# Ten of the feature attention's first sixteen row maxima made in the tail of the differential attention

**Trace summary.** One profiled execution on the slowest core, in us unless ns is written; L12 is line 12 of the kernel. 1 busy time (PEld: TensorE's weight loads), 2 busy tenths in 40 slices (PEclk: granted clock), 3 DMA queues, 4 the chain that ended last, 5 costly groups with the idle time before them and its releaser, 6 DMA issues. The chain is left out here.

```text
span 1330.7 us, 27523 instructions
## 1 busy us (share of the span) xinstructions
PE 1215.3 (91%) x9976; PEld 963.9 (72%) x9976; DVE 958.9 (72%) x1862; ACT 709.2 (53%) x1475; POOL 454.5 (34%) x537
## 2 busy tenths in 40 slices
PE   4999988988888779798899999999997999999998
PEld 3677764444444557697677878788786899999998
DVE  5899986888887376887567778677775668555555
ACT  2778763777778546000466565656653463333332
POOL 1444642354553224565552423323240301112210
PEclk8999997999999988899999999999999999999999
DMA  5111161133231210000400000000000300000001
GB/s 173 36 36 37 46 147 32 41 80 95 77 94 35 55 60 0 1 0 13 135 9 4 4 8 4 8 4 8 4 1 9 87 25 25 25 25 25 1 1 64
DMA packets 58660, 51.04 MB, mean 38 GB/s; under 512 B 9064, under 2 KB 50888, under 8 KB 58184
## 3 DMA queue, kind: packets, MB, share of 16 engines
q1 hardware_dynamic: 58574, 49.88, 13.4%
HBM read 37.93 MB, written 11.53 MB: 37 GB/s over the span
## 5 line engine op out<-in xcount | busy, mean ns | idle before, releaser
L842 DVE TENSOR_REDUCE fa_neg_max<-psum 128x2 f32<-128x512 f32 x256 | 163.6, 685 | 35.6 <-PE psum L1015 34.7
L901 ACT ACTIVATE fa_probs<-psum 128x1024 f32<-128x1024 f32 x128 | 130.3, 1020 | 45.5 <-PE psum L1020 44.9
L1872 PE MATMUL psum<-mo_xT_high,mo_w_high 128*128 128x256 f32 x512 | 145.2, 284 | 3.0 <-DVE mo_xT_low L2706 2.8
L1872 PE MATMUL psum<-mo_xT_low,mo_w_high 128*128 128x256 f32 x512 | 144.9, 283 | 0.0
L1872 PE MATMUL psum<-mo_xT_high,mo_w_low 128*128 128x256 f32 x512 | 144.2, 282 | 0.0
L2538 ACT ACTIVATE mo_silu<-psum 128x256 f32<-128x256 f32 x128 | 49.0, 384 | 155.0 <-PE psum L1872 155.0
L2672 DVE TENSOR_TENSOR mo_mid<-mo_silu,psum 128x256 f32<-128x256 f32 x128 | 53.6, 419 | 92.8 <-ACT mo_silu L2538 92.7
L1015 PE MATMUL psum<-stacks_k_stack,stacks_q_stack 48*128 48x256 bf16 x512 | 93.5, 287 | 16.7 <-DVE fa_neg_max L842 7.7
L2008 POOL TENSOR_TENSOR ga_probs<-ga_probs,ga_top 128x1024 f32<-128x1024 f32 x16 | 30.5, 1905 | 203.6 <-DVE ga_top L2162 203.6
L1872 PEld LDWEIGHTS psum<-mo_xT_high,mo_w_high 128*128 128x128 f32 x512 | 97.0, 189 | 3.4 <-DVE mo_xT_low L2706 3.0
L1872 PEld LDWEIGHTS psum<-mo_xT_low,mo_w_high 128*128 128x128 f32 x512 | 97.2, 190 | 0.0
(11 more groups left out here) (434 smaller groups left out, 3548.0 us busy)
## 6 DMA issues: line engine op xcount, KB each, us to landing
k_parts<-da_k_parts SPq DMA_DIRECT2D x96, 64.0 KB, 2.0
stacks_k_stack<-k_parts SPq DMA_DIRECT2D x32, 192.0 KB
q_parts<-stacks_parts SPq DMA_DIRECT2D x48, 64.0 KB, 2.0
stacks_q_stack<-q_parts SPq DMA_DIRECT2D x32, 96.0 KB
x<-in_x SPq DMA_DIRECT2D x4, 512.0 KB, 7.7
da_context<-in_ctx SPq DMA_DIRECT2D x4, 512.0 KB, 7.9
stacks_q_stack<-q_parts SPq DMA_DIRECT2D x32, 64.0 KB
fa_context<-in_ctx SPq DMA_DIRECT2D x16, 128.0 KB, 2.2
```

The costliest lines, as they stand in the source:

```text
L842: nc.vector.tensor_reduce(neg_max[:, b, :, head_at(h)], ps[:, h % 2, :].rearrange("p (q k) -> p q k", q=2), AX.X, ALU.max, negate=True).th ...
L901: nc.scalar.activation(probs[:, g].rearrange("p h k q -> p h (k q)"), ps[:, 2 + 2 * (g % 2):4 + 2 * (g % 2), :], ACT.Exp).then_inc(exp_don ...
L1872: done = nc.tensor.matmul(out, lhsT[i], rhs[j], start=start and k == 0, stop=stop and k == 2)
```

**Old kernel.**

| what | value |
|---|---|
| time, median of 3 (lowest, highest) | 1336.93 us (1335.71, 1339.19) |
| profiled execution, own time / span | 1332.79 / 1330.7 us |
| mean granted TensorE clock | 0.974 |
| busy share PE, DVE, ACT, POOL | 91%, 72%, 53%, 34% |
| last differential turn 15 starts (PE L629) | 197.74 us |
| last row statistics of the differential attention (DVE L581) | 210.50 us |
| first work of the feature attention (SP L795) | 212.42 us |
| load of fa_w_out issued (SP L796) | 212.84 us |
| first score product of the feature attention (PE L1015) | 213.30 us |
| first split of maxima (POOL L980 to L986), start to end | 219.28 to 220.40 us |
| fa_values cleared (POOL L957), start, duration | 212.71, 3.52 us |
| last maximum of tile 0 ends (DVE L842) | 225.38 us |
| granted clock over 180:213, 213:219, 219:235, 235:245 us | 1.00, 0.60, 0.50, 0.85 |

**Reference program.**

```python
x = x + _L0_attn_ref(_layernorm(x), Wq, Wk, Wv, Wo, lam_q1, lam_k1, lam_q2, lam_k2, g)   # differential attention
x = x + _L0_xattn_ref(_layernorm(x), ctx_2048, ctx_2048, W)                              # feature attention
...                                                                                      # four more sublayers

def _L0_xattn_ref(q, k, v, W):          # attention between the 256 features, over 8 channels of a head
    qh = q.reshape(Bq, H, D, Tq)        # H = 8, D = 8, Tq = 256
    kh, vh = k.reshape(Bq, H, D, Tk), v.reshape(Bq, H, D, Tk)
    a = jnp.einsum('bhdq,bhdk->bhqk', qh, kh) * SCALE
    p = jax.nn.softmax(a, axis=-1)      # needs the maximum of each row of a
    y = jnp.einsum('bhqk,bhdk->bhdq', p, vh).reshape(Bq, Cq, Tq)
    return jax.nn.selu(jnp.einsum('oc,bct->bot', W, y))
```

**Patch.** Ten of the sixteen maxima of tile 0 are made in turns 15 and 16 of the differential attention: PE makes the scores in bank 4 or 5 in turn, DVE reduces them into a tile that now belongs to both sublayers. The semaphore of the first tile's stack load is its own. In the feature attention both counts of the maxima start at ten, turn -1 leaves out the ten, and the clearing of the values on POOL stands behind the first split of maxima.

```diff
+EARLY_MAXIMA = 10
...
+        self.neg_max = sb("neg_max", [P, 2, 2, C_HEADS])                      # in FeatureStacks
...
+    def largest(self, core, bank, slot, b, h, q):
+        lane = slice(LANE * (h % LANES), LANE * (h % LANES) + MAX_ROW)
+        return core.nc.tensor.matmul(core.psum[:, bank, q * E:(q + 1) * E], self.q_stack[lane, slot, b, h // LANES, q * P:(q + 1) * P],
+                                     self.k_stack[lane, slot, b, h // LANES, :], start=True, stop=True)
+
+    def take_maximum(self, core, bank, b, h):
+        return core.nc.vector.tensor_reduce(self.neg_max[:, b, :, head_at(h)], core.psum[:, bank, :].rearrange("p (q k) -> p q k", q=2),
+                                            AX.X, ALU.max, negate=True)
...
 # differential attention, SyncE
-                stacks.load_q(sp, n, n, stacked)
-                stacks.load_k(sp, n, n, stacked)
+                stacks.load_q(sp, n, n, stacked if n else first_stacked)
+                stacks.load_k(sp, n, n, stacked if n else first_stacked)
...
 # differential attention, VectorE
+            def early_maxima(first, last):
+                for n in range(first, last):
+                    dve.wait_ge(early_scored, n + 1)
+                    stacks.take_maximum(core, 4 + n % 2, n // C_HEADS, n % C_HEADS).then_inc(early_taken, 1)
...
                 if valid(t - 1):
                     dve.wait_ge(squares_ready, t)
                     nc.vector.tensor_reduce(square_sum[:], by_head(squares[:]), AX.X, ALU.add).then_inc(square_sums, 1)
+                if at(t, TILES - 1):
+                    early_maxima(0, 3)
+                if at(t, TILES):
+                    early_maxima(6, 7)
                 if valid(t + 1):
                     maxima(1)
...
                     nc.vector.tensor_tensor(by_head(scaled[:]), by_head(attn[:]), rms_inv[:, :, None].to_broadcast([P, D_HEADS, D_DV]),
                                             ALU.mult).then_inc(scaled_ready, 1)
+                if at(t, TILES - 1):
+                    early_maxima(3, 6)
+                if at(t, TILES):
+                    early_maxima(7, EARLY_MAXIMA)
...
             pipeline(dve, turn)
             dve.wait_ge(stats_done, TILES)
+            dve.wait_ge(early_taken, EARLY_MAXIMA)
...
 # differential attention, TensorE
+            def early_scores(first, last):
+                if first == 0:
+                    pe.wait_ge(first_stacked, 16 * (LANES + LANES * PARTS))
+                    pe.wait_ge(shifted[1], TILES)
+                    pe.wait_ge(ones_loaded, 16 * LANES)
+                for n in range(first, last):
+                    if n >= 2:
+                        pe.wait_ge(early_taken, n - 1)
+                    for q in range(2):
+                        done = stacks.largest(core, 4 + n % 2, 0, n // C_HEADS, n % C_HEADS, q)
+                    done.then_inc(early_scored, 1)
...
                     score(1)
+                if at(t, TILES - 1):
+                    early_scores(0, 2)
                 if valid(t):
                     turn_probs(1)
...
                         done.then_inc(heads_psum, 1)
+                if at(t, TILES - 1):
+                    early_scores(2, 4)
                 if valid(t - 1):
                     if at(t, TILES):
+                        early_scores(6, 8)
                         keep_clock(core, 3, 10)
                     pe.wait_ge(scaled_ready, t)
...
                     done.then_inc(attnT_psum, 1)
+                if at(t, TILES):
+                    early_scores(8, EARLY_MAXIMA)
...
                     done.then_inc(heads_rows, 1)
+                if at(t, TILES - 1):
+                    early_scores(4, 6)
                 if valid(t - 1):
                     pe.wait_ge(attnT_ready, t)
...
 # feature attention, VectorE
+            dve.sem_inc(max_taken, EARLY_MAXIMA)
+
             def maximum(tile, b, h):
+                if isinstance(tile, int) and 16 * tile + 8 * b + h < EARLY_MAXIMA:
+                    return
                 dve.wait_ge(max_scored, 16 * tile + (8 * b + h + 1))
...
 # feature attention, GpSimd
                 if isinstance(t, int) and t == -1:
                     pool.sem_inc(split_done, 1)
+                if valid(t + 1):
+                    split_max(t + 1, 0)
+                if isinstance(t, int) and t == -1:
                     clear_values()
-                if valid(t + 1):
-                    split_max(t + 1, 0)
...
 # feature attention, TensorE
+            pe.sem_inc(max_scored, EARLY_MAXIMA)
...
-                        if valid(t + 1):
+                        early = isinstance(t, int) and 16 * (t + 1) + 8 * b + h < EARLY_MAXIMA
+                        if valid(t + 1) and not early:
                             if (b, h) == (0, 0) and started(t + 1, RING):
                                 pe.wait_ge(stacked[ring(1)], LOADS * rounds(1))
-                            if not isinstance(t, int) or 8 * b + h >= 2 or t + 1:
-                                pe.wait_ge(max_taken, 16 * (t + 1) + (8 * b + h - 1))
+                            pe.wait_ge(max_taken, 16 * (t + 1) + (8 * b + h - 1))
...
                         for half in range(2):
-                            if valid(t + 1):
-                                taken = largest(ring(1), b, h, half)
+                            if valid(t + 1) and not early:
+                                taken = stacks.largest(core, h % 2, ring(1), b, h, half)
```

More of the change, by code:

```diff
@@ L274, in differential_attention @@
         first_offset = sem("first_offset")
+        first_stacked, early_scored, early_taken = sem("first_stacked"), sem("early_scored"), sem("early_taken")
         LOADS = 7 * 16
@@ L340, in _ @@
             sp.wait_ge(projection_loaded, 32)
-            sp.wait_ge(stacked, 16 * (LANES + LANES * PARTS) * RING)
+            sp.wait_ge(first_stacked, 16 * (LANES + LANES * PARTS))
+            sp.wait_ge(stacked, 16 * (LANES + LANES * PARTS) * (RING - 1))
             sp.wait_ge(k_stored, 16 * TERMS * TILES)
@@ L745, in feature_attention @@
         values = sb("values", [P, RING, 2, 2 * C_HEADS, V_COLS])
-        neg_max = sb("neg_max", [P, 2, 2, C_HEADS])
+        neg_max = stacks.neg_max
         max_rest = sb("max_rest", [P, 2, 2, C_HEADS])
@@ L838, in _ @@
             nc.vector.memset(slope[:], SELU_SCALE * SELU_ALPHA).then_inc(consts_set, 1)
+            dve.sem_inc(max_taken, EARLY_MAXIMA)
             def maximum(tile, b, h):
+                if isinstance(tile, int) and 16 * tile + 8 * b + h < EARLY_MAXIMA:
+                    return
                 dve.wait_ge(max_scored, 16 * tile + (8 * b + h + 1))
-                nc.vector.tensor_reduce(neg_max[:, b, :, head_at(h)], ps[:, h % 2, :].rearrange("p (q k) -> p q k", q=2),
-                                        AX.X, ALU.max, negate=True).then_inc(max_taken, 1)
+                stacks.take_maximum(core, h % 2, b, h).then_inc(max_taken, 1)
             def row_stats(tile):
@@ L992, in turn @@
                     pool.sem_inc(split_done, 1)
-                    clear_values()
                 if valid(t + 1):
                     split_max(t + 1, 0)
+                if isinstance(t, int) and t == -1:
+                    clear_values()
                 if valid(t - 1):
```

**Estimate beforehand.** The prediction took the seam of the two attentions to be bound by a chain, with no engine full. Prologue gain and tail cost, -6.1 + 3.4 = -2.7 us, took 1336.9 to 1334.2 us, range 1330.5 to 1338.0.

**Outcome.** Run time stayed within half a per cent, down by 0.32%.

| what | before | after |
|---|---|---|
| time, median of 20 (lowest, highest) | 1334.49 us (1328.70, 1339.19) | 1329.68 us (1327.07, 1336.33) |
| ratio after to before, 95% interval | | 0.9968 (0.9954 to 0.9982), so 4.3 us less (2.4 to 6.1) |
| the same change timed again (12 and 23 runs) | 1332.77 us | 1330.29 us, ratio 0.9985 (0.9965 to 1.0006) |
| profiled execution, own time / span | 1332.79 / 1330.7 us | 1335.50 / 1333.4 us |
| first turn of the probabilities in turn 15 (PE L629, after: L668) | 197.74 us | 199.43 us |

The change makes the kernel a little faster. The profiled execution of the changed kernel took 1335.50 us, 5.8 us more than its median, so the two spans say nothing of the change, and the seam, the place where the first sublayer ends and the second begins, has to be read by itself.

The account below looks back on a forecast made before the run.

Parts of the forecast that it names:

- The gain of the prologue: Feature attention's prologue: ten maxima (6.9 us of DVE) leave, the turn of the maxima comes earlier; gain about 6.1 us.
- the six maxima left and the norm's 0.8 us: Feature attention's prologue, before turn 0: this DVE work was claimed to fit into 5.6 us.
- The cost of the tail: Last turns of the differential attention: reciprocal 3.3 us later, last four maxima hidden or filling idle time; cost about 3.4 us.
- The clock: Danger case: the granted clock's fall comes into the tail itself, some 5 us are lost there, for 1339 us.
- All behind is shifted alone: Everything behind the seam was claimed only to shift in time, since a barrier ends each sublayer.
- the sum's base: Whole kernel: the time before the change, taken as 1336.9 us, from which 2.7 us were subtracted to give 1334.2 us.
- Within 0.3%: Whole kernel: time within 0.3% of before, chance 0.63; faster by over 0.3% had 0.27, slower by over 0.3% 0.10.

Follow-up runs that it names:

- the tail's half alone: Changed kernel, but the feature attention again makes all sixteen maxima and clears its values first; -0.4 us (-2.4 to +1.6) against the kernel before.

**Why the prediction was near in its difference and wrong in its time.**

**The main cause of the outcome** is the difference of two lengths at the seam, which makes up 2.4 us of it. The prologue of the feature attention, from the last row statistics of the differential attention to the first score product of turn 0, went from 14.5 to 9.1 us; the last two turns of the differential attention went from 12.8 to 15.7 us. With each half of the change alone, the traces show -5.37 us and +2.96 us, which is the -2.4 us of both together. The whole change was 4.3 us faster (2.4 to 6.1) in twenty runs and 2.0 us (-0.8 to 4.7) when it was timed again. With the prologue's half alone (the ten maxima set to zeros and the tail left as it was), the kernel was 8.4 us faster (6.4 to 10.4), more than its seam gives; the clock, below, has a part in that.

**The gain of the prologue** was said to be 6.1 us: PE turns the first maxima into rows 1.8 us after the first score product instead of 7.9, and turn 0 starts 3.8 us behind that, released by the transfer of the rows. It was 5.4 us. The turn of the maxima did come early, at 1.3 us, but the transfer did not release turn 0, which came 4.9 us behind the turn, released by DVE's maxima. The claim that the six maxima left and the norm's 0.8 us fit beside the transfer missed a collision: fa_mean, an operation of the norm on 128x16 elements, took 1.83 us beside GpSimd's clearing of the values, which the change had moved to that moment, and four maxima came behind it. With the norm's moments computed before the clearing, fa_mean took 0.17 us, the transfer released turn 0 again, and the prologue took 8.2 us, 0.9 us less. The Trainium skill, SBUF — State Buffer, Who interferes with whom, says that a DVE operation in a mode that uses both of its ports and a GpSimd operation exclude one another for a whole instruction, that tensor_scalar can be such an operation, and that tensor_reduce never is on this chip. By that rule fa_mean waits and the maxima do not; the trace agrees, with fa_mean ending 0.02 us after the clearing and the maxima at 0.67 us beside it.

Ten ready maxima are not enough by themselves: GpSimd must also split them at once. With the clearing put back ahead of the split, the prologue lost 2.2 of its 5.4 us, turn 0 started 3.83 us behind the turn of the maxima, and the kernel's time could not be told from that before (+0.8 us, -1.5 to +3.1).

**The cost of the tail** was said to be 3.4 us, out of the order of the queues: the third maximum, ahead of the scaling in DVE's queue, waits for a score that PE makes behind its heads, and the fifth, ahead of the reciprocal, for one behind the turn of the heads. It was 2.96 us, by just these waits: the scaling moved by 2.1 us against turn 15's start and the reciprocal by 2.9 (3.3 was forecast), and the last three maxima filled the 2.12 us of idle time. With eight maxima, placed so that none holds a step of the tail for a later product of PE, the tail grew by only 0.4 us, though they are 5.5 us of DVE.

**The clock** was forecast only as a danger: that its fall comes into the tail. No trace shows that: it fell 3.7 us behind the last row statistics before, and 5.2 and 4.1 us behind them in the two traces of the changed kernel. Half a clock costs the prologue little: twelve maxima in a row took 8.26 us with the clock at half for nearly all of them, and 7.88 us where it fell in their midst. It costs turn 0 more. Where the clock was back after 8.6 to 9.1 us of turn 0, the rest of the feature attention took 225.5 to 225.7 us, and 226.5 to 227.6 where it took 13 us and more. That differs from launch to launch of the same code. With the tail's half alone, 1.2 of its 3.0 us came back in this way in the trace, and the time was -0.4 us (-2.4 to +1.6) from before, less than the 1.7 us that the trace leaves. "All behind is shifted alone" held for the order of the work and not for its length.

**The step that failed** is the last one, the sum's base: "1336.9 becomes 1334.2 us". 1336.93 us was a median of three runs, whose scatter is several microseconds; twenty runs of the same kernel gave 1334.49 us, 2.4 us less. Of the 4.5 us between the forecast and the measured 1329.68 us, 2.4 are that base, and 2.1 the difference between 2.7 and the 4.8 of the two medians. With 1334.5 as its base, the same sum gives 1331.8 us, and the same range around it, from 3.7 us below, holds the measured time. So the failed term is the base, of three runs, and not the gain or the cost at the seam: their errors, 0.7 and 0.4 us, nearly cancel (2.7 forecast, 2.4 measured). That they cancel is luck, as the gain missed a collision. "Within 0.3%" as the likeliest outcome was missed by little (the ratio says 0.32% less, 0.18 to 0.46), and the second timing lies within it (0.15%).

**What stays open** is the part between the seam's 2.4 us and the first timing's 4.3. Behind the seam the traces differ by how often the clock falls, in the same code too: 882.4 and 879.5 us behind the feature attention. The launches show what this is worth: within one kernel the time grew by 0.25 to 0.36 us with each us at half, in eight series of ten or more launches. The mean granted clock was 0.976 in the twenty launches of the changed kernel and 0.974 in the twelve of the second timing, which is 64 and 70 us at half; an estimate from that is 1.5 to 2.2 us, near the 2.3 that the two timings differ by (the clocks of the kernel before are known for the second timing alone, 0.973). Over seven timings, of the changed kernel and of variants of it, the time differed from what the trace showed up to the end of the feature attention by between -2.1 and +1.2 us, in both directions. That looks like scatter, but the kernel with the prologue's half alone had a mean clock of 0.979 in six launches, above the 0.973 of 29 launches of the kernel before, and the timed differences of the two halves do not add up to that of the whole (-0.4 and -8.4 us against -4.3 and -2.0). So a change at the seam may also change, in a fixed way, how long the clock is at half. Whether it does so in the changed kernel, and why, stays open.

**What to carry to other kernels.**

Work that is moved into idle gaps of an engine costs what it makes its neighbours wait for, not its own length: read the queue of the engine that feeds it, and put each piece behind the product that it needs and ahead of nothing that was ready sooner (0.4 us for eight maxima, 3.0 us for ten). When a path is shortened, look at what now runs beside it, here a clearing that had been harmless. And before a change of a few microseconds is added to a base, ask how far the median of three runs can be from that of twenty: here 2.4 us, as much as the change itself.

**What was not expected of the hardware.**

- A DVE tensor_scalar of 16 elements a partition took 1.83 us instead of 0.17 beside a GpSimd memset, 0.76 and 0.45 us in two kernels where less of the memset was left; each ended within 0.05 us of the memset's end. DVE's tensor_reduce out of PSUM was not slowed (0.67 us).
- At the seam the granted clock was at half for 23.9 us before, and for 13.7 to 20.5 us in the other traces, 17.1 and 13.7 us in two launches of the same code. The Trainium skill, TensorE: Matmul & The Clock Gate, What's actually happening, says that the clock has only two states, full and half; the traces agree, with 1.00 or 0.50 in every 2 us piece at the seam that holds no step.
- The tail and the prologue repeated to 0.02 us in two launches of the same code, while its whole time ranged over 9.3 us in twenty runs. Much of that range goes with the clock: 0.25 to 0.36 us of time for each us at half, with correlations of 0.67 to 0.91.
